# A graph attention layer's last tail: its small steps laid out anew over VectorE, ScalarE and GpSimd, its sums in two halves

### Which function is being tuned?

```python
h = maximum(layernorm(x), 0)                       # x: 4096 x 128
logx = logmap0(h);  Wx = logx[:, 1:] @ W_gcn       # then h_in = logmap0(proj(expmap0(...)))
h = h_in @ W_att
e = h @ a_att[:128] + (h @ a_att[128:]).T
att = softmax(where(adj > 0, e, -9e15), axis=1)    # adj: 4096 x 4096, int32
emb = proj(elu(att @ h))
out = x + expmap0(sigmoid(logmap0(emb)))
```

### Which lines change?

- Chunk 4's sums are made in two halves of 256 columns with a signal each; ScalarE copies the first half and VectorE the second (one copy of 512 columns in two pieces on ScalarE before).
- elu: the minimum with 0 is taken ahead of the exponential, together with the division, and add and maximum are one operation behind it.
- Roots: exp(-ln/2) with one Newton step and no reciprocal, in the VectorE tails too (exp(ln/2) and a reciprocal before); arccosh is ln(root(q) + root(1+q)); sinh and cosh take a second exponential in place of a reciprocal.
- Chunk 4's sigmoid: the second half's scaling is a VectorE product and one wide exponential; the last exponential is split in halves, and VectorE squares three of the four blocks (two before).
- Small operations of chunk 2 go to VectorE, between masks; chunk 3's stay on GpSimd. ScalarE squares chunk 3's rows ahead of the copy of chunk 4's sums.
- Chunk 4 is stored in two halves; the last two tiles come in 2 and 4 pieces (only the last before, in 4). The wait for the stores stands behind the branch.

```diff
+LAST = TILES - 1
+PIECES = {LAST - 1: 2, LAST: 4}
...
-POOLED = (2, 3)
-EXP_M = A["exp_n"] + 1
+POOLED = (3,)
...
-    (3, 1): [(2, 0)], (3, 2): [(2, 1)], (4, 1): [(3, 0)], (4, 2): [(3, 1)], (4, 4): [(2, 7)], (4, 5): [(2, 8)],
+    (3, 1): [(2, 0)], (3, 2): [(2, 1)], (3, 4): [(2, 2)], (3, 5): [(2, 3)], (3, 6): [(2, 4)],
+    (4, 1): [(3, 0)], (4, 2): [(2, 5), (3, 1)], (4, 3): [(2, 6)], (4, 4): [(2, 7)], (4, 5): [(2, 8)],
     (4, 7): [(4, 0), (4, 1), (4, 2), (4, 3), (4, 4), (3, 7), (3, 8), (4, 5), (4, 6), (4, 7), (4, 8)]}
...
-SCALAR_ORDER += [(3, 3), (3, 4), (3, 5), (4, 0), (3, 6), (4, 1), (3, 7), (4, 2), (3, 8)]
+SCALAR_ORDER += [(3, 3), (3, 4), (3, 5), (3, 6), (4, 0), (3, 7), (4, 1), (3, 8), (4, 2)]
...
-            for c in range(CHUNKS):
+            for c in range(CHUNKS - 1):
                 eng.wait_ge(tail_dve[c], V["o1"])
                 if c in POOLED:
                     eng.wait_ge(tail_pool[c], G["col0"])
                 B = slice(FIRST[c], FIRST[c] + CHUNK[c])
                 eng.dma_start(out_blocks[:, B, :], xs[:, B, :]).then_inc(stored, 16)
+            for h in range(2):
+                eng.wait_ge(tail_dve[-1], V[f"o{h}"])
+                B = slice(FIRST[-1] + 2 * h, FIRST[-1] + 2 * h + 2)
+                eng.dma_start(out_blocks[:, B, :], xs[:, B, :]).then_inc(stored, 16)
...
             if 0 in stages:
-                for h in range(2):
+                for h, blocks in enumerate(halves_of):
                     eng.wait_ge(tm, mb + (h + 1))
-                    step(eng.reciprocal(s["rden"][:, h * n // 2:(h + 1) * n // 2], Z[:, h, 0:n // 2, 0]))
+                    B = slice(blocks[0], blocks[-1] + 1)
+                    step(eng.reciprocal(s["rden"][:, B], Z[:, h, 0:n // 2, 0]))
+                    own(f"rden{h}")
+                    step(eng.scalar_tensor_tensor(out=Eo[:, B, :], in0=Z[:, h, 0:n // 2, :], scalar=0.0,
+                                                  in1=s["rden"][:, B].to_broadcast([P, n // 2, D]),
+                                                  op0=ALU.min, op1=ALU.mult))
                 for h, blocks in enumerate(halves_of):
-                    own(f"rden{h}")
                     B = slice(blocks[0], blocks[-1] + 1)
                     step(eng.tensor_tensor(yo[:, B, :], Z[:, h, 0:n // 2, :],
                                            s["rden"][:, B].to_broadcast([P, n // 2, D]), op=ALU.mult))
                 for h, blocks in enumerate(halves_of):
                     eng.wait_ge(ta, ab + A[f"e{h}"])
+                    own(f"z{h}")
                     B = slice(blocks[0], blocks[-1] + 1)
-                    step(eng.tensor_scalar(out=Eo[:, B, :], in0=Eo[:, B, :], scalar1=1.0, scalar2=-1.0,
-                                           op0=ALU.min, op1=ALU.add))
-                    own(f"em{h}")
-                    step(eng.tensor_tensor(yo[:, B, :], yo[:, B, :], Eo[:, B, :], op=ALU.max),
-                         2 if h == 1 and lean else 1)
+                    step(eng.scalar_tensor_tensor(out=yo[:, B, :], in0=Eo[:, B, :], scalar=-1.0, in1=yo[:, B, :],
+                                                  op0=ALU.add, op1=ALU.max), 2 if h == 1 and lean else 1)
...
-                step(eng.tensor_scalar(out=spo[:, 1, :], in0=s["q"], scalar1=1.0, scalar2=None, op0=ALU.add))
+                step(eng.tensor_scalar(out=spo[:, 1, :], in0=s["q"], scalar1=Q_MIN, scalar2=None, op0=ALU.max))
+                step(eng.tensor_scalar(out=spo[:, 2, :], in0=s["q"], scalar1=Q_MIN, scalar2=1.0,
+                                       op0=ALU.max, op1=ALU.add))
             if 3 in stages:
                 eng.wait_ge(ta, ab + A["exp1"])
-                step(eng.reciprocal(sp_ro, sp_eo))
-                own("re")
-                step(eng.tensor_tensor(sp_ro, spo, sp_ro, op=ALU.mult))
-                own("quot")
-                step(eng.tensor_tensor(sp_so, sp_eo, sp_ro, op=ALU.add))
+                own("one_q")
+                step(eng.tensor_tensor(sp_ro, spo, sp_eo, op=ALU.mult))
+                own("prod")
+                step(eng.scalar_tensor_tensor(out=sp_no, in0=sp_ro, scalar=-0.5, in1=sp_eo,
+                                              op0=ALU.mult, op1=ALU.mult))
+                own("near")
+                step(eng.scalar_tensor_tensor(out=sp_so[:, 1:3, :], in0=sp_no[:, 1:3, :], scalar=1.5,
+                                              in1=sp_ro[:, 1:3, :], op0=ALU.add, op1=ALU.mult))
                 own("root")
-                step(eng.tensor_scalar(out=s["u"], in0=sp_so[:, 1, :], scalar1=0.5, scalar2=-1.0,
-                                       op0=ALU.mult, op1=ALU.add))
-                step(eng.tensor_scalar(out=s["m"], in0=sp_so[:, 0, :], scalar1=HALF_ROOT, scalar2=S_EPS,
-                                       op0=ALU.mult, op1=ALU.max))
-                own("m")
-                step(eng.scalar_tensor_tensor(out=s["w"], in0=s["u"], scalar=EPS, in1=s["m"],
-                                              op0=ALU.max, op1=ALU.add))
-                step(eng.reciprocal(s["ryn"], sp_so[:, 0, :]))
+                step(eng.tensor_tensor(s["w"], sp_so[:, 1, :], sp_so[:, 2, :], op=ALU.add))
+                step(eng.scalar_tensor_tensor(out=s["ryn"], in0=sp_no[:, 0, :], scalar=1.5, in1=sp_eo[:, 0, :],
+                                              op0=ALU.add, op1=ALU.mult))
             if 4 in stages:
                 eng.wait_ge(ta, ab + A["ln_w"])
                 own("ryn")
-                step(eng.scalar_tensor_tensor(out=s["f"], in0=s["acosh"], scalar=-1.0 / HALF_ROOT,
-                                              in1=s["ryn"], op0=ALU.mult, op1=ALU.mult))
+                step(eng.scalar_tensor_tensor(out=s["f"], in0=s["acosh"], scalar=-1.0 / TAIL_ROOT,
+                                              in1=s["ryn"], op0=ALU.mult, op1=ALU.mult), 2 if lean else 1)
+                if not lean:
+                    own("f")
+                    B = slice(n // 2, n)
+                    step(eng.tensor_tensor(yo[:, B, :], yo[:, B, :], s["f"][:, B].to_broadcast([P, n // 2, D]),
+                                           op=ALU.mult))
             if 5 in stages:
                 if not lean:
+                    eng.wait_ge(ta, ab + A["sig0"])
+                    square_sums(sigo, "ssq", halves_of[0], count=False)
                     eng.wait_ge(ta, ab + A["sig"])
-                    square_sums(sigo, "ssq", halves_of[1])
+                    square_sums(sigo, "ssq", halves_of[1][1:])
                     own("half")
                 eng.wait_ge(ta, ab + A["ssq0"])
                 step(eng.tensor_scalar(out=s["ns"], in0=s["ssq"], scalar1=NORM2_MIN, scalar2=ROOT_SCALE,
                                        op0=ALU.max, op1=ALU.mult), 2 if lean else 1)
             if 6 in stages:
                 eng.wait_ge(ta, ab + A["exp2"])
-                step(eng.reciprocal(s["re2"], s["e2"]))
-                own("re2")
-                step(eng.tensor_tensor(s["quot2"], s["ns"], s["re2"], op=ALU.mult))
-                own("quot2")
-                step(eng.tensor_tensor(s["root2"], s["e2"], s["quot2"], op=ALU.add))
-                own("root2")
-                step(eng.reciprocal(s["rn"], s["root2"]))
+                own("ns")
+                step(eng.tensor_tensor(s["prod2"], s["ns"], s["e2"], op=ALU.mult))
+                own("prod2")
+                step(eng.scalar_tensor_tensor(out=s["near2"], in0=s["prod2"], scalar=-0.5, in1=s["e2"],
+                                              op0=ALU.mult, op1=ALU.mult))
+                own("near2")
+                step(eng.scalar_tensor_tensor(out=s["root2"], in0=s["near2"], scalar=1.5, in1=s["prod2"],
+                                              op0=ALU.add, op1=ALU.mult))
+                step(eng.scalar_tensor_tensor(out=s["rn"], in0=s["near2"], scalar=1.5, in1=s["e2"],
+                                              op0=ALU.add, op1=ALU.mult))
...
             elif 7 in stages:
-                eng.wait_ge(ta, ab + A["exp_n"])
-                step(eng.reciprocal(s["ren"], s["en"]))
-                own("ren")
+                eng.wait_ge(ta, ab + A["exp_m"])
+                own("rn")
+                step(eng.tensor_tensor(s["diff"], s["en"], s["ren"], op=ALU.subtract))
                 step(eng.tensor_tensor(s["hsum"], s["en"], s["ren"], op=ALU.add))
-                step(eng.tensor_tensor(s["diff"], s["en"], s["ren"], op=ALU.subtract))
                 own("diff")
-                step(eng.scalar_tensor_tensor(out=s["F"], in0=s["diff"], scalar=0.5 / HALF_ROOT, in1=s["rn"],
+                step(eng.scalar_tensor_tensor(out=s["F"], in0=s["diff"], scalar=0.5 / TAIL_ROOT, in1=s["rn"],
                                               op0=ALU.mult, op1=ALU.mult))
+                own("hsum")
...
             if 0 in phases:
                 eng.wait_ge(acc_sem, acc_val)
-                for h in range(2):
-                    I = slice(h * n * P // 2, (h + 1) * n * P // 2)
```

(138 more changed lines are left out.)

26 lines of the change are left out of this document (10 added, 16 removed).

### What does the profiler show before the change?

How to read it: one execution, slowest core, us unless ns; L and a number is a source line. 1 busy time by engine, 2 the same in 40 slices (tenths; PEclk the granted TensorE clock), 3 DMA queues, 4 the chain that set the end, 5 groups by cost and what they waited for, 6 DMA issues and landing times.

```text
span 187.1 us, 2684 instructions
## 1 busy us (share of the span) xinstructions
PE 149.8 (80%) x780; PEld 84.1 (45%) x780; DVE 127.8 (68%) x493; ACT 85.9 (46%) x344; POOL 60.3 (32%) x123
## 2 busy tenths in 40 slices
PE   0489998049999999999999999999898988784000
PEld 0379998024556555654444454444353333231000
DVE  0799994779999640089829579737788448684742
ACT  2147998149600000326880226790235596156550
POOL 4496000004888421034502824610003304610400
PEclk9999999955999999999999999999999999999555
DMA  4999999999999999999999999999999999977011
GB/s 136 331 260 212 215 215 215 210 215 212 215 212 213 215 214 216 208 215 213 213 215 214 214 214 215 211 215 213 214 212 216 211 212 216 210 129 300 36 56 58
DMA packets 11103, 38.06 MB, mean 203 GB/s; under 512 B 1232, under 2 KB 1872, under 8 KB 11088
## 3 DMA queue, kind: packets, MB, share of 16 engines
q0 software_dynamic: 9648, 33.56, 89.8%
q1 hardware_dynamic: 1296, 4.19, 6.0%
q10 hardware_dynamic: 144, 0.13, 0.3%
HBM read 69.34 MB, written 2.10 MB: 382 GB/s over the span
## 4 chain that ended last, share of the span: by engine, by line
PE 49%; DMA 27%; ACT 9%; DVE 9%; issue 2%; POOL 1%; DVEq 0%
PE acc L1078 39%; DMA raw<-in_adj_t_dram 25%; PE spare L1065 3%; DMA xs<-in_x_dram 3%; ACT acc L913 2%; PE Z L1027 2%; PE acc L1027 2%; DVE masks L669 2%; PE acc L1018 2%; DVE z L677 1%; PE Z L1010 1%; ACT split L922 1%; ACT E L550 1%; DVE masks L807 1%; PE Z L609 1%
## 5 line engine op out<-in xcount | busy, mean ns | idle before, releaser
L1078 PE MATMUL acc<-masks,split 128*128 128x512 bf16 x512 | 117.2, 384 | 5.4 <-DVE masks L807 5.4
L1078 PEld LDWEIGHTS acc<-masks,split 128*128 128x128 f16 x512 | 50.2, 101 | 64.3 <-DVE masks L807 9.2
L807 DVE TENSOR_SCALAR masks<-raw,w_bf 128x1024 bf16<-128x1024 bf16 (+1 forms) x160 | 59.5, 431 | 16.2 <-DMA raw<-in_adj_t_dram 12.2
L624 POOL DMA_DIRECT2D raw<-in_adj_t_dram x63 | 45.4, 742 | 72.9 <-DVE masks L807 64.8
L550 ACT ACTIVATE E<-y 128x127 f32<-128x127 f32 x60 | 17.7, 299 | 7.3 <-DVE y L387 7.1
L373 DVE RECIPROCAL s_rden<-Z 128x4 f32<-128x4 f32 (+1 forms) x10 | 1.7, 176 | 17.4 <-PE Z L609 17.4
L557 ACT ACTIVATE accS<-acc,hmean 128x512 f32<-128x512 f32 (+1 forms) x10 | 5.5, 597 | 16.6 <-PE acc L1078 16.6
L977 ACT ACTIVATE hmean<-spare 128x1 f32<-128x1 f32 x1 | 0.2, 172 | 27.6 <-PE spare L1065 27.6
L550 ACT ACTIVATION_READ_ACCUMULATOR E<-y 128x1 f32 x60 | 11.4, 190 | 0.0
L1065 PEld LDWEIGHTS spare<-c_gr,H 128*128 128x128 f32 x64 | 10.1, 200 | 2.5 <-issue 0.3
L582 ACT ACTIVATE y<-y,s_f 128x128 f32<-128x128 f32 x32 | 9.9, 390 | 2.9 <-DVE s_f L419 1.7
(11 more groups left out here) (156 smaller groups left out, 147.1 us busy)
## 6 DMA issues: line engine op xcount, KB each, us to landing
raw<-in_adj_t_dram POOLq DMA_DIRECT2D x63, 512.0 KB, 32.9
xs<-in_x_dram SPq DMA_DIRECT2D x4, 512.0 KB, 7.2
out_dram<-xs SPq DMA_DIRECT2D x3, 512.0 KB, 3.6
raw<-in_adj_t_dram POOLq DMA_DIRECT2D x4, 128.0 KB, 46.3
out_dram<-xs SPq DMA_DIRECT2D x2, 256.0 KB, 2.4
masks<-in_weights_dram ACTq DMA_DIRECT2D x1, 128.5 KB, 5.2
```

The source lines that it names most:

```text
L624: eng.dma_start(raw[:, tile % SLOTS, :], adj_t[tile]).then_inc(raw_in[tile % SLOTS], 16)
L807: ins = eng.tensor_scalar(out=by_block(masks, tile % MASKS, c_i)[:, j, :], in0=by_block(raw, tile % SLOTS, c_i)[:, j, :], scalar1=0.0, sca ...
L1078: ins = nc.tensor.matmul(sums[c_i][:, I], part[:, b, :], m[:, I], start=(part is hi and b == 0), stop=(part is lo and b == NB - 1))
```

### What were the times without the change?

| | |
|---|---|
| time, median of 3 runs | 188.74 us (188.48 to 189.08) |
| profiled execution | 188.9 us, span 187.1 us |
| busy: TensorE, VectorE, ScalarE, GpSimd | 149.8, 127.8, 85.9, 60.3 us |
| chain that ended last: TensorE, DMA, ScalarE, VectorE | 49%, 27%, 9%, 9% of the span |
| last mask of the adjacency starts | 168.36 us |
| last operation on the result's rows starts | 182.27 us (four in 1.14 us) |
| last store, 256 KB, issue to landing | 2.4 us (median of two) |

### What was expected?

Loads bound the body, and only the serial tail of chunk 4 behind them sets the end; 1.34 us of savings there against 0.25 us of added mask delay gave -1.1 us: 187.6 us, range 186.8 to 188.7.

### Did it help?

Change in run time: -1.1%.

The changed kernel takes 186.81 us (median of 6 runs, 186.59 to 186.95) against 188.77 us for the kernel before (6 runs): a ratio of 0.9894, 95% interval 0.9880 to 0.9908. The forecast was 1.1 us less; it is 2.0 us less, at the lower edge of the range that was given.

The account below looks back on a forecast made before the run.

Parts of the forecast that it names:

- the sum of the terms: Whole kernel: 1.34 us of savings in chunk 4's serial tail against 0.25 us of added delay, -1.1 us, giving 187.6 us.
- the copies: Copy of chunk 4's last sums: 0.84 us in two ScalarE pieces becomes one piece on each of two engines, about 0.42 us less.
- The end: Last store of chunk 4: half the bytes, an estimated 0.2 us less.
- The roots and the result: Chunk 4's tail: one dependent step fewer in the first root, no reciprocal ahead of the result, about 0.3 us less together.
- The exponentials and squares: Chunk 4's tail: exponentials split over ScalarE and VectorE, about 0.27 us less; squares one on ScalarE, three on VectorE, about 0.15 us less.
- The elu: Tail's elu: the fold of min and add (0.29 us a half) is paid back by a minimum ahead of the exponential.
- The delay of the masks: VectorE, last two tiles: chunk 2's small operations between masks, only 0.27 us of waiting left, add 0.25 us.
- The strongest way to a slower kernel: Last chunk's 256-column products take half as long again, 1.8 us more for the last two tiles, about 190 us; slower: 0.11.

### Why was the prediction wrong: the direction right, the gain too small?

The forecast was that a serial tail behind the last load sets the end, and that the change shortens it: 186.8 to 188.7 us, likeliest 187.6 us, 1.1 us less. It took 186.81 us, 2.0 us less. Direction and place were right. The last mask started at 168.36 us before and 168.39 us after; from there to the last operation on rows it took 13.91 us before and 12.25 us after, and from the end of the rows to the end of the span 3.66 and 3.10 us. These two, 1.66 and 0.56 us, are the gain in the traces (spans of 187.06 and 184.87 us); the medians, 188.77 and 186.81 us, give 1.96 us.

**Main cause: shorter steps in the chain of chunk 4's tail.** With the roots, the exponentials, the squares and the last reciprocal of before put back, and all else as changed, the kernel took 187.83 us, 1.02 us more; 0.95 us of it stood in the trace between the first reciprocal and the last rows (elsewhere the tail came 0.30 us later to its first reciprocal, and the end was 0.26 us shorter). In the chain of waits each of these steps hands over to another engine or to the next step of its own engine, so what goes there goes from the whole.

**The step that failed is the sum of the terms.** It left two things of the change at nothing without a reason: the wait for the stores moved behind the branch, 0.37 us, and the second-last tile in two pieces, 0.30 us in the trace. It held a third, the new order of the elu, to pay for itself, where it gave 0.16 us in the trace. It put the main cause at 0.72 us, which measured 0.95 us, and it was saved from a larger error by a term that was too large, the copies. Term by term:

- The end. The sum had 0.2 us for a last store of half the size. It gave 0.56 us in the traces, and 0.48 us in the time when the end of before was put back (187.29 us). The store itself was priced right: from the end of the rows to the end of the wait for the stores it took 2.92 us before and 2.72 us after. What the sum left out is that this wait now stands behind the branch: from the end of the wait to the end of the span it took 0.74 us before and with the end put back, 0.37 us after. This is the largest single error of the sum. (The 2.4 us given for the last store before is a median of two stores; the last one alone landed after 2.9 us.)
- The roots and the result. The sum had 0.3 us by counting operations; the stretches measured 0.29 and 0.21 us, and 0.23 and 0.26 us when these steps were put back.
- The exponentials and squares. Forecast 0.42 us, measured 0.48 us, and 0.47 us when they were put back.
- The elu. The sum held that the minimum ahead of the exponential pays back the folded operation. The stretch from the first reciprocal to the norms fell by 0.26 us; putting the old elu back gave 0.16 us of this in the trace. The minimum of the second half runs under the exponential of the first (171.20 to 171.62 us, the exponentials from 171.12 us), which hides part of its price. The time of that run (186.63 us) doesn't resolve it. The other 0.10 us may be chunk 3's squares, which kept ScalarE until 171.84 us before and now run ahead of the copy: the first exponential started 0.90 us behind the first reciprocal before, 0.76 us with the old elu in the changed kernel. No run puts the squares back alone.
- The copies. The sum took 0.42 us off because one of two copies went to another engine. With whole sums and both copies on ScalarE the first reciprocal came only 0.14 us later, and the time was the same (186.82 us). Only the first half's copy is on the path: VectorE works on that half for 0.54 us before it can take the second. This step was wrong.
- The delay of the masks. The sum added 0.25 us because VectorE had only 0.27 us of waiting left ahead of the last two tiles. With chunk 2's small operations back on GpSimd the tail was 0.12 us shorter. So the delay is there and half as large, and it was more than paid by the second-last tile in two pieces, whose masks need not wait for all of it. With that tile loaded whole TensorE began the last two tiles' products 2.19 us ahead of the last mask instead of 2.48 us, and the first reciprocal came 0.30 us later in the trace; the median time (186.80 us) did not show it.

So the stretch up to the first reciprocal measured -0.42 us where the sum had -0.17 us, but not for the reason given. The strongest way to a slower kernel, products of 256 columns that take half as long again, did not come: 32 of them took 3.67 us, 16 of 512 columns took 3.63 us.

**What the change did not gain.** With chunk 2's small operations on GpSimd as before and all else as changed, the kernel took 185.70 us, 1.11 us less. In the traces 0.12 us of that is the work itself, and 0.11 us is a last mask that started earlier. The other 0.90 us lie behind the last rows: in the changed kernel an 8 KB packet on the instruction queue falls among those of the last store, which lands 2.7 us after its issue; in that run no such packet falls there, and it landed after 1.8 us. As far as these runs show, the length of VectorE's program decides it, not GpSimd's work: 104 empty steps at the head of VectorE's program, with no work moved, gave the same end (2.19 us behind the rows, landing after 1.8 us). They cost more than that elsewhere (187.44 us), as they started VectorE at 10.84 us instead of 5.74 us. The kernel before has such a packet in its last store too (landing after 2.9 us), so this is no part of the measured gain; it is a further 0.9 us that the change left lying.

Open: why times of kernels that differ by 0.2 to 0.3 us in the trace overlap. What varies besides is as large: in the traces of the changed kernel and of the four others that left its end as it was and have the packet, the end took 2.84 to 3.10 us, and the last mask of all but the one with empty steps started between 168.18 and 168.73 us. As one execution of each was traced, it isn't shown that this is why.

### What carries over to other kernels?

Where a tail has nothing behind it, anchor both timelines at the last load and cut the tail into stretches: here the shorter steps gave 1 us together, though each operation takes only some 0.2 us. Then go through the list of changes and give each a price: of the two that had none here, the larger gave 0.37 us. When work is split over two engines, ask which half the next engine can start on, for only that half is on the path. And look at the last stores for packets of the instruction queue before a move of a few operations is judged by its time: here 24 instructions fewer in one engine's program were worth 0.9 us, while 2 to 7 fewer left the packet where it was.

### What did the runs show of the hardware?

An instruction packet of 8 KB among the packets of a store delays it: the last 128 KB landed after 2.43 to 2.69 us in the five traces with it and after 1.79 us in the two without. In the kernel before, the last store's stretch from 183.5 to 187.1 us shows it too:

```profile
GB/s 0 0 0 0 0 0 0 0 159 410 341 364 341 364 364 364 114 23 23 23 0 23 23 23 23 23 0 0 0 0 0 0 0 0 0 0 0 0 0 0
...
q14 instruction: 1, 0.01, 1.3%
...
out_dram<-xs SPq DMA_DIRECT2D x1, 256.0 KB, 2.9
```

The store runs at 340 to 410 GB/s and then trickles at 23 GB/s for 0.8 us. The Trainium skill ("CRC Debugging", Comparing the Two Runs) says that queue 14 holds the DMAs that refill the sequencers' instructions; the rows agree, as they call its packets "instruction". Where the packet falls went with the length of VectorE's program: the one with chunk 2 on GpSimd is 24 instructions shorter than the changed kernel's (586 and 610 records in the traces), the one with empty steps 104 longer (714), and both end alike. At the other lengths seen, 572 to 610, a packet starts 0.95 to 1.01 us behind VectorE's last operation on the rows. The Trainium skill ("Vector Engine (DVE) Microarchitecture Reference", Instruction fetch and dispatch) gives 64 bytes for an instruction, by which 8 KB would be 128 of them, an estimate; the two programs that end alike, 128 apart, agree with it.

An empty step that only adds to a semaphore is not free: 104 of them, 0.09 us apart, moved VectorE's first operation from 5.74 to 10.84 us.

With the wait for the last store ahead of the branch the span ended 0.74 us behind the end of that wait (two traces), with the wait behind the branch 0.37 us (seven traces).
